# Three more groups return their expert results tile by tile, and scatters wait one batch later

**Profiler page.** The page is one execution under the profiler, slowest core; times in us unless marked ns, Lnnn a source line. Parts: engine busy times, 40 slices in busy tenths (PEclk is TensorE's granted clock), DMA queues, the critical chain, the costliest instruction groups (busy, mean ns, idle before and its releaser), DMA issues.

```text
span 897.3 us, 16069 instructions
## 1 busy us (share of the span) xinstructions
PE 828.3 (92%) x4898; PEld 626.4 (70%) x4898; DVE 632.7 (71%) x2152; ACT 516.3 (58%) x1049; POOL 505.5 (56%) x589
## 2 busy tenths in 40 slices
PE   7999899999999999989998899988899999979993
PEld 7668586857677587667767577866667787567773
DVE  5397688896875866788758867679776558854445
ACT  3877757667777648566655555653654544514441
POOL 3169373768434278882756347347525446666753
PEclk9999999999999999999999999999999999989997
DMA  9700000000011012120123123211123331222333
GB/s 295 286 0 2 0 1 1 2 15 30 27 31 42 7 54 65 31 64 23 54 80 89 39 74 98 54 37 45 53 67 101 95 93 35 66 66 85 96 121 121
DMA packets 66245, 57.10 MB, mean 64 GB/s; under 512 B 7739, under 2 KB 59195, under 8 KB 65947
## 3 DMA queue, kind: packets, MB, share of 16 engines
q1 hardware_dynamic: 57235, 37.65, 13.9%
q0 software_dynamic: 8640, 17.74, 6.4%
q10 hardware_dynamic: 288, 0.67, 0.3%
HBM read 27.39 MB, written 28.65 MB: 62 GB/s over the span
## 4 chain that ended last, share of the span: by engine, by line
PE 40%; POOL 21%; issue 14%; DVE 12%; DMA 7%; ACT 5%; SPq 0%; POOLq 0%; DVEq 0%; ACTq 0%
PE psum L805 8%; PE psum L536 8%; PE psum L825 6%; POOL c_y L1784 5%; POOL sorted_x L1756 5%; PE psum L755 2%; POOL sorted_l L1756 2%; PE psum L616 2%; DMA e_sx<-sorted_x 1%; PE psum L740 1%; PE psum L745 1%; POOL m_seg L1692 1%; POOL sent_y L1796 1%; DMA m_cv<-sorted_l 1%; PE psum L847 1%
## 5 line engine op out<-in xcount | busy, mean ns | idle before, releaser
L1756 POOL DMA_INDIRECT sorted_x<-g_xn,r_slot x96 | 96.3, 1003 | 79.2 <-DVE r_slot L1239 44.3
L1784 POOL DMA_INDIRECT c_y<-sorted_y,r_slot x96 | 93.1, 970 | 67.0 <-DMA sorted_y<-e_y 29.0
L805 PE MATMUL psum<-gu_w,e_sx 128*128 x368 | 127.0, 472 | 2.0 <-DVE m_ch L1057 1.0
L825 PEld LDWEIGHTS psum<-d_w,e_h 88*128 88x128 f32 x736 | 91.1, 191 | 17.4 <-issue 13.9
L825 PE MATMUL psum<-d_w,e_h 88*128 x736 | 99.3, 278 | 2.5 <-ACT e_h L1413 1.0
L805 PEld LDWEIGHTS psum<-gu_w,e_sx 128*128 128x128 f32 x368 | 66.2, 195 | 33.8 <-issue 13.3
L1260 DVE TENSOR_TENSOR e_h<-e_h,psum 128x352 f32<-128x352 f32 x96 | 47.7, 501 | 57.1 <-ACT e_h L1592 56.8
L1592 ACT ACTIVATE e_h<-psum 128x352 f32<-128x352 f32 x96 | 42.8, 450 | 73.0 <-PE psum L805 72.1
L1413 ACT ACTIVATE e_h<-psum 88x512 f32<-88x512 f32 x96 | 54.3, 572 | 45.7 <-PE psum L536 44.9
L531 PE MATMUL psum<-ones 128*128 128x128 f32 x494 | 69.5, 285 | 1.9 <-POOL ones L1820 1.9
L531 PEld LDWEIGHTS psum<-ones 128*128 128x128 f32 x494 | 64.2, 200 | 6.7 <-issue 2.4
(11 more groups left out here) (246 smaller groups left out, 2052.2 us busy)
## 6 DMA issues: line engine op xcount, KB each, us to landing
e_sx<-sorted_x SPq DMA_DIRECT2D x66, 128.0 KB, 2.2
sorted_y<-e_y SPq DMA_DIRECT2D x66, 128.0 KB, 1.8
m_cv<-sorted_l SPq DMA_DIRECT2D x22, 130.0 KB, 2.2
xs<-in_x SPq DMA_DIRECT2D x8, 256.0 KB, 6.9
sorted_x<-c_y SPq DMA_DIRECT2D x4, 512.0 KB, 14.2
sorted_l<-c_y SPq DMA_DIRECT2D x4, 512.0 KB, 17.0
c_y<-sent_y SPq DMA_DIRECT2D x8, 256.0 KB, 3.5
out<-xs SPq DMA_DIRECT2D x7, 256.0 KB, 2.4
```

The costliest lines, as they stand in the source:

```text
L805: last = e.matmul(two.banks[j].tile[:, 0:2 * IEXP], e_xT[k % 4][:, j * P:(j + 1) * P], gu_w[:, bass.ds(which[j] * (2 * IEXP), 2 * IEXP)], ...
L825: last = e.matmul(bank.tile[:, j * P:(j + 1) * P], e_hT[s][0:IHALF, (2 * j + c) * P:(2 * j + c + 1) * P], d_w[:, bass.ds(which[j] * (2 * D ...
L1756: e.indirect_dma_start(out=sorted_x[n] if g < LAST else sorted_l[g - LAST], out_offset=bass.IndirectOffsetOnAxis(ap=r_slot[n][:, k, t:t + ...
L1784: e.indirect_dma_start(out=c_y[i % 2][:, k, j, :], out_offset=None, in_=sorted_y[n], in_offset=bass.IndirectOffsetOnAxis(ap=r_slot[n][:, k ...
```

**Old kernel.**

| | us |
|---|---|
| median of 3 runs | 901.54 |
| lowest and highest | 895.01, 901.88 |
| the profiled execution | 898.6 |
| its span, first to last instruction | 897.3 |

**Computes.**

```python
x = x + 0.5 * _L0_ffn_ref(_layernorm(x), ...)     # dense FFN with gated low-rank parts
x = x + _L0_attn_ref(_layernorm(x), ...)          # Mamba-2 block: conv, scan over the sequence
x = x + 0.5 * _L0_ffn_ref(_layernorm(x), ...)
x = x + 0.5 * _L1_ffn_ref(_layernorm(x), ...)     # experts: 2 of 8 for each token, and a shared expert
x = x + _L1_attn_ref(_layernorm(x), ...)          # attention through one context matrix per sequence
x = x + 0.5 * _L1_ffn_ref(_layernorm(x), ...)     # the experts again
```

**Modification.** It makes five edits.

1. `SENT_GROUPS = (3, 4, 5, 6, 7)` takes the place of `LAST`: groups 3 to 5 are returned by sends as well. `l_xn` is then used in turn: from the third sent group on, `gates(i)` waits until the scatters of the group two before have landed (`free_for`).
2. From group 4 on (`SLID`), a group's scatters raise two semaphores in turn, four and four, and each batch of four waits for the batch in front of the last (`moved_to`).
3. SP writes nine more loads of zeros at the start (three for each new table).
4. The semaphores of the late weights are one, `w_late`; every user waits for all four loads.
5. The ranks are set anew.

```diff
-LAST = ROUNDS * NGROUP - 2
-NLAST = ROUNDS * NGROUP - LAST
+SENT_GROUPS = (3, 4, 5, 6, 7)
+SENT_BLOCKS = [GB * g + m for g in SENT_GROUPS for m in range(GB)]
+
+SLID = 4
...
-PACE = 3.12
...
+SORTED_AT = [7.0, 7.0, 7.0, 4.0, -1.0, -1.0, -1.0, 24.0]
...
+PACE = 3.27
...
-SECOND_AT = [161.0, 194.0, 193.0, 265.0, 411.0, 459.0, 575.0, 545.0]
...
+SECOND_AT = [176.0, 209.0, 208.0, 281.0, 431.0, 426.0, 545.0, 515.0]
...
-SEND_AT = [72.0, 10.0]
+SEND_AT = [150.0, 125.0, 252.0, 159.0, 158.0]
...
+        def given(i):
+
+            return l_xn[SENT_BLOCKS.index(i) % 4]
+
+        def free_for(i):
+
+            nth = SENT_BLOCKS.index(i)
+            had = SENT_GROUPS[nth // GB - 2]
+            return [("m_Y", min(4 * (i + 1), 4 * NBLK))] if nth < 4 else scattered(had)
+
...
+            g, t = divmod(k - 4, PAIRS)
+            if g in SENT_GROUPS:
+                return f"sent{k % 4}", sent(k % 4, k - 3)
+            return f"sy{k % 4}", 16 * (plain(g) * PAIRS // 4 + t // 4 + 1) if k >= 4 else 0
+
+        def scattered(g):
+
+            some = TOPK * NT // 2 * len([h for h in range(SLID, g + 1) if h % 2 == g % 2])
+            return [(f"scatter{g % 2}", 16 * (TOPK * NT * (g // 2 + 1) - some)), ("slid", 8 * TOPK * NT * max(0, g - SLID + 1))]
...
-                yield (T + 5.5, 0.8, ("bank", 1), ("w_gates", 16), ("g_xT", i + 1), ("s_res", i - 1),
+                yield (T + 5.5, 0.8, ("bank", 1), ("w_late", 16 * 4), ("g_xT", i + 1), ("s_res", i - 1),
...
+            def moved_to(g, begun):
+
+                if g < SLID:
+                    return f"scatter{g % 2}", moved_by(g // 2 * TOPK * NT, begun)
+                four = begun // UNDER_WAY
+                if four % 2:
+                    return "slid", 16 * (TOPK * NT // 2 * (g - SLID) + four // 2 * UNDER_WAY)
+                return f"scatter{g % 2}", scattered(g - 2)[0][1] + 16 * (four // 2 * UNDER_WAY)
+
...
-                        moved = moved_by(g // 2 * TOPK * NT, TOPK * t)
+                        signal, moved = moved_to(g, TOPK * t)
...
-                  + [combine(i) for i in range(GB * LAST)] + [send(n, t) for n in range(NLAST) for t in range(PAIRS)]
+                  + [combine(i) for i in range(ROUNDS * NBLK) if i not in SENT_BLOCKS] + [send(n, t) for n in range(len(SENT_GROUPS)) for t in range(PAIRS)]
...
-            for n in range(NLAST):
+            for n in range(len(SENT_GROUPS)):
```

**Forecast.** Bound by TensorE's work plus holes in which nothing is ready for it. From the profiled 898.6 us, -16.8 - 8 + 9.8 + 2 + 2 = -11.0 gives 887.6; predicted 888 us, range 874 to 905.

**Outcome.** The kernel now needs 2.9% less time.

The changed kernel takes 873.31 us (median of 4 runs, 870.56 to 875.16), the kernel before 899.89 beside it; the ratio is **0.971**, interval 0.966 to 0.976. So the change gains 26.6 us. A second comparison of the same kernel gave 0.972 (0.969 to 0.975).

The account below looks back on a forecast made before the run.

Parts of the forecast that it names:

- 57 us of fillers: Sign named for a right forecast: TensorE's fillers come to 57 us, from 69.5.
- Part 3: Outside the two holes, mostly around experts of groups 2 and 3: 35 more fillers at 0.281 us each, +9.8 us.
- Part 1: Second hole, between groups 5 and 6: its work runs at well-fed slack, 42.2 us instead of 59, -16.8 us.
- Part 4: TensorE idle time that goes with the new fillers: 0 to 9.8 us, taken as +2.
- Part 5: More POOL and DVE work beside TensorE's expert pairs: +2 us, from 0 to +6.
- Part 2: First hole, between experts of groups 3 and 4: fillers fall from 34 to 9, -8 us.
- Part 6: Scatter wait costs nothing from group 4 on, before up to 2 us three times a group; gain inside both holes.
- Part 7: Nine loads of zeros at the start, 16 us, hidden behind six slices; joined `w_late` and new `gates` wait also free.
- A: Rival, more gain: Part 3 and Part 4 cost nothing, first-half ranks only name existing idle waits; 876 us, chance 10%.
- B: Rival, no gain: attention work stays late behind scatters, holes return as waits without fillers; 900 to 904 us, chance 21%.
- C: Rival, slower: POOL's scatter block delays sends and `e_y` copies, 5 to 10 us holes in groups 4 to 6; 910, 21%.
- C's turning point: Block length from which C sets in, outlasting the expert pairs that cover it: some 19 us.

Follow-up runs that it names:

- `wait_newest`: The changed kernel, every instruction in the same order, with the old scatter wait put back in groups 4 to 7: 895.15 us, ratio 0.9952 to the kernel before.
- the swap: First-part ranks exchanged: the changed kernel with the old ones, 900.17 us; the kernel before with the new ones, 929.02 us.
- `more_work`: The changed kernel with four more memsets on POOL at each send and a second `l_place` per tile on DVE: 880.05 us, ratio 0.9781 to the kernel before.

**Where the prediction was wrong, and what of it was right.**

The right direction, the right hole and 57 us of fillers; the gain was 26.6 where I had 11.0 to 13. What failed are terms of the sum, three of them. Part 3 charged every filler elsewhere its full time (+9.8): up to group 2 I had a loss of 1.9 us, and the trace shows a gain of 6.1. Part 1 closed the second hole with the clock held as it was: -16.5 for groups 5 to 7, where the trace has -23.3. And parts 4 and 5 added 4 us that show as a loss in no stretch. The sum has no term for the granted clock, which runs through these rows. By place, with the predicted part in fillers (half the records of the trace, 0.281 us each):

| stretch | predicted | measured |
|---|---|---|
| to group 1 | 8 fewer fillers, -2.2 | -6.9 |
| group 2 | 14.5 more, +4.1 | +0.8 |
| groups 3, 4 | -8 and 28 more (+7.9), -0.1 | +1.0 |
| groups 5 to 7 | -16.8 and +0.3, -16.5 | -23.3 |
| parts 4 and 5 | +4 | within the rows above |

- **Part 1, the second hole: right in kind, too small by about 7 us.** Group 6's first copy comes 4.6 us behind group 5's last (763.3 and 758.7), where it was 70.6, and TensorE is idle for 1.2 of the 25 us from 740 to 765. My estimate took the slack of a well-fed stretch and held the clock as it was; but some 3.7 us of low clock, estimated as 0.02 x 184.5, went with the hole, and some 3 us of work moved from here to before group 4's last copy. My largest bound, the whole slack of 20.8, was passed for that reason.
- **The missing term is the granted clock**, 7.5 us of the 28.1 in these two traces and 5 in the mean of all executions. My rows had it (0.97 at 590 to 641 and at 804 to 885), and I read only the busy columns beside it. `wait_newest` shows the coupling with nothing else changed: 12.8 us of waits brought 10 us of low clock.
- **Part 2, the first hole: right in sum, in part by luck.** -8 with the 28 new fillers around groups 3 and 4 gives nothing, and nothing is what came (+1.0). But the clock of this part rose from 0.98 to 1.00, about 3 us, and some 3 us of work came in from behind it, and I had neither.
- **Part 3, +9.8 for fillers elsewhere: the rule was wrong, the sum less so.** I charged each at 0.281 us as TensorE time. Doubled, each one added cost 0.08 to 0.12; at the number in use all together they pay for themselves. What one marks is a planned wait. Group 2 had 14.5 more of them (+3.8 us) and lost 0.8 us, since idle time there fell by 1.4 and useful busy time by 1.6. The gain of 6.9 us before group 2, from the ranks alone, was not in my sum at all, as I looked there for fillers only.
- **Part 4, +2 of idle time: fell.** Idle time fell everywhere but in the last stretch of 14 us, 6.5 in sum.
- **Part 5, +2 for POOL and DVE: too small.** An equal amount of work on top cost 6 us, the upper end of my bound. If the change's own work cost as much, the rest of it gained more than 26 us; that it did is argued, not shown.
- **Part 6, the wait: mechanism right, worth misplaced.** The block runs at 1.27 us without a landing between, and I left the wait in parts 1 and 2. In this order it is not a share but a condition: with the old wait it gains 4.3 us, with the looser one 26. Before, the wait was worth 3.8 us.
- **Part 7: right.** The zeros' loads move 392 GB/s from 25 to 50 us, where it was 220, and TensorE is busy 23.67 of the 25 us in both kernels.
- **The rivals.** A, the same gain without parts 3 and 4, 876, came nearest. B fell: the one wait of TensorE for the attention's work that stands out is 2.2 us behind DVE's `k_qkv`, though B's hole, gates behind a block of scatters, opens in `wait_newest`. C fell: none of DVE's idle time at the copy to `e_y` was behind a send, 20.3 of 20.6 us was TensorE's. The block was 19.9 us long to the end of its last scatter, past the 19 at which I had put C's turning point, and no hole came: that point was too early. Scatters of the sending groups took 969 ns and sends 973 at 74% DVE, 1% more than the 960 of the earlier trace rows. The 1054 of the earlier trace rows, which I took for 10% a DMA, is a mean of a median of 978 and two long ones, 1366 and 1787 ns. By the rule of the Trainium skill, "SBUF — State Buffer", section "Who interferes with whom", a start would be held up for the whole length of a VectorE instruction that runs in a two-port mode. This trace shows long starts, but few where C needs them: 2 of those 195 took more than 1.1 us (1223 and 1265 ns), and 14 of the 96 other indirect DMAs, earlier in the run, up to 1668 ns. Whether a VectorE instruction in such a mode ran beside them is not shown.

**What to carry to other kernels.**

A hole in TensorE's work can cost more than its length: here the holes of 3.9 us and of 2.5 of 3 us had pairs at the low clock behind them. Read the clock column of the stretch behind each hole, and give it a term, from more than one execution. Fillers in an order show where waits are planned; price a change by the waits it closes, not by their number (here 0.08 to 0.12 us for each one too many, 6 and 10 us for having none). When a block of DMAs on an in-order queue is just covered by the work behind it, one landing inside it is worth more than its time: here 4.8 us of landings a group, 22 us in the run, and 4 us where the block was not covered anyway.

**What was not expected.**

- This order and the looser wait need each other: 3.8 and 4.3 us separately, 26 together, and 13 for an order planned for the old wait.
- Removing all fillers lets the mean clock fall only from 0.980 to 0.951 and from 0.988 to 0.962, and costs 0.6 and 1.2%; doubling costs 2.3 and 2.6%. The number in use beats both; nothing between was tried.
- What stays open: which of the ranks of the first part give its 6.9 us (neither half of the swap did), and how much of `more_work`'s 6 us is POOL's and how much DVE's. Neither was tried apart. Nor was the share of the joined `w_late`.
